# A table of slots made by one-hot products instead of scatters, and closing sums loaded in eighths

## The chip, the core and the metric

The kernel runs on one core of a Trainium2 chip. A core has five engines with queues of their own: TensorE (PE; its weight loads are listed as PEld), VectorE (DVE), ScalarE (ACT), GpSimd (POOL) and SyncE (SP), which here only starts DMAs. Engines wait for one another by semaphores, written out by hand in this kernel. Each engine takes its instructions in order. DMAs that GpSimd starts are in one DMA queue (q0, "software_dynamic"), those of SyncE in another (q1); all run on the core's 16 DMA engines. The metric is the time of one execution in microseconds (us), lower is better.

## The reference, cut to what matters

```python
x = x + conv_block(ln_c(x), ...)          # pixel shuffle, Mamba scan, pixel unshuffle
t = to_tokens(x)                          # 2304 tokens of 512 channels
xf = ln_t(t)
scores = softmax(xf @ gate_w.T)           # 8 experts
topk_w, topk_idx = top_k(scores, 2)
topk_w = topk_w / (sum(topk_w) + 1e-20)
combine = sum(one_hot(topk_idx, 8) * topk_w[..., None], axis=1)
y = sum over e of combine[:, e] * ((silu(xf @ w1[e]) * (xf @ w3[e])) @ w2[e])
shared = (silu(xf @ sw1) * (xf @ sw3)) @ sw2
x = from_tokens(t + y + shared)
```

All is float32. x is 4 images of 512 channels and 24 x 24 pixels; an expert has 512 x 1024 weights in w1 and w3 and 1024 x 512 in w2.

## The kernel before

**Scan** (0 to about 1310 us). The first part, with the scan, is done in 24 chunks (`NCH`) of 96 pixels (`CP`), 6 per image (`JC`). A chunk's normalised tokens go to the DRAM tensor `xrows`, its gate logits to the tile `Lg`, where token 96*g + p stands at partition p and column g.

**Tiles** (from about 1310 us). The experts work in tiles of 128 tokens: first 18 tiles (`SHT`) of all tokens in order with the shared expert's weights, tiles 0 to 17, then up to 43 tiles (`RTT`) of tokens sorted by expert, tiles 18 to 60. In a tile t TensorE does (lines 1433 to 1481): the up-projections (`up`, line 1444), the transposes of the next tile's tokens (`x_transpose`, line 1426), the down-projection of tile t-1 (`down`, line 1456), and the transposes of the activations (`act_transpose`, line 1467, into banks 5 and 6). VectorE does two gates per tile (`gate`, lines 1139 and 1142) and two copies of the transposed activations (`actT_copy`, line 1148), which come when TensorE is already in the next tile's up-projections. ScalarE does two silus, a copy of transposed tokens and a copy of the result. SyncE loads tokens from `xrows` and stores results to `yrows`; it waits for `r_done` once, behind tile 7's store, before it loads the first routed expert's weights.

**Routing.** It runs on VectorE between its parts of tiles 1 to 6, as chains in which each instruction waits for the one before (`link`). Two choices (s = 0, 1) for each of 24 columns g give 48 columns. `places` (line 1086) gives each token and choice its place; a place is 43 tiles' worth of 128 slots. GpSimd (lines 561 to 573) then scatters the pairs (token, weight) of these 48 columns, 96 rows of 8 bytes each, into the DRAM tensor `slots`, loads it back as `tab` [128, 43, 2], and casts its tokens into `tabi`. Empty slots keep what a store at the program's start (line 320) has put there: a spare token and the weight 0. `tabi` names the rows that a routed tile gathers and adds to; `tab[..., 1]` is the weight in the routed gates. `take_counts` (line 1078) fetches two products of counts that TensorE does in tile 4 (`counts`, line 1412), between its down-projection and its transposes: TensorE then waits for `r_cp`, since bank 5 and 6 are used by both. `tables` (line 1117) gives each tile its expert's number and ends with `r_done`. The scratch of all this lies in `WS1`, the buffer into which the first routed expert's weights go later.

**Loops.** The tiles stand partly one by one and partly in loops on each engine: TensorE's first loop takes tiles 5 to 16 (line 1503), VectorE's tiles 6 to 17 (line 1170), ScalarE's tiles 3 to 16 (line 858).

**End.** When all is added into `yrows`, SyncE loads it in four pieces of one image (line 403), [96, 6, 512] each, into `ysum`. TensorE transposes each of the 24 chunks (line 1525), VectorE adds it to X (line 1181), and SyncE stores half images (line 408, [512, 288] each), 8 in all, each as soon as three chunks are added (`c_x`).

The wait for the four loads and the loads themselves:

```python
sp.wait_ge(t_yps, NT)
sp.wait_ge(s_w, 32 + 48 * E)
for b in range(B):
    sp.dma_start(ysum[b], yrows[b * PIX:(b + 1) * PIX, :].rearrange("(j q) c -> q j c", j=JC)).then_inc(c_ld[b], 16)
```

Of the kernel before, what the change touches and what calls it, by code (L numbers as in the profile page):

```python
# [5 lines left out]
def bass_metaformer_mamba_moe_kernel(nc, x, token, in_w, conv_w, conv_b, xp_w, dtp_w, dtp_b,  # L6
# [3 lines left out]
    ds = bass.ds  # L10
# [41 lines left out]
    slots = nc.dram_tensor("slots", (P * RTT, 2), fp32, kind="Internal").ap()  # L52
# [4 lines left out]
    with ctx:  # L57
# [14 lines left out]
        dsti = sb("dsti", [CP, 2, NCH], i32)  # L72
        pk = sb("pk", [CP, 2, NCH, 2])
        tab = sb("tab", [P, RTT, 2])
        tabi = sb("tabi", [P, RTT], i32)
# [83 lines left out]
        s_zero, s_slots = sem("spare_rows_written"), sem("slots_preset")  # L159
# [49 lines left out]
        r_place = sem("r_places_known")  # L209
        r_sc, r_tab, r_idx = sem("r_slots_scattered"), sem("r_slots_loaded"), sem("r_slot_tokens_cast")  # L210
# [11 lines left out]
        c_ld = [sem(f"c_sum_loaded{b}") for b in range(B)]  # L222
# [14 lines left out]
        ysum = [WALL[0:CP, b * JC * C:(b + 1) * JC * C].rearrange("p (j c) -> p j c", j=JC) for b in range(B)]  # L237

        rt = [WS1[0:CP, k * NCH * E:(k + 1) * NCH * E] for k in range(6)]
        cmp3 = WS1[0:CP, 2048:2048 + NCH * E * E]  # L240
# [3 lines left out]
        tileno = sb("tileno", [CP, RTT], i32)  # L244
        small = WS1[0:CP, 4096:4096 + 8 * RTT].rearrange("p (a t) -> p a t", a=8)
# [42 lines left out]
        def _(sp):  # L288
# [31 lines left out]
            sp.dma_start(slots.rearrange("(p t) a -> p (t a)", p=P), tab[:, :, :].rearrange("p t a -> p (t a)")).then_inc(s_slots, 16)  # L320
# [77 lines left out]
            sp.wait_ge(t_add[0], 16 * ((RTT + 1) // 2))  # L398
            sp.wait_ge(t_add[1], 16 * (RTT // 2))
            sp.wait_ge(t_yps, NT)  # L400
            sp.wait_ge(s_w, 32 + 48 * E)
            for b in range(B):
                sp.dma_start(ysum[b], yrows[b * PIX:(b + 1) * PIX, :].rearrange("(j q) c -> q j c", j=JC)).then_inc(c_ld[b], 16)
# [10 lines left out]
        def _(pool):  # L414
# [8 lines left out]
            pool.iota(tabi[:, :], pattern=[[0, RTT]], base=TOK, channel_multiplier=1)  # L423
            pool.iota(dsti[:, :, :], pattern=[[0, 2], [CP, NCH]], base=0, channel_multiplier=1)
            pool.memset(tab[:, :, 1], 0.0)
# [7 lines left out]
            pool.iota(tileno[:, :], pattern=[[1, RTT]], base=0, channel_multiplier=0)  # L433
            for q in range(3):
                pool.wait_ge(s_const, 5 + q)
                if q == 0:
                    pool.tensor_copy(tab[:, :, 0], tabi[:, :])
                    pool.tensor_copy(pk[:, :, :, 0], dsti[:, :, :])
# [134 lines left out]
            pool.wait_ge(r_idx, 1)  # L573
# [295 lines left out]


        @block.vector
        def _(v):
# [164 lines left out]
            q4i = smalli2[:, :]  # L1037
            til, end, base, one8 = (small[:, a, 0:E] for a in range(1, 5))
# [27 lines left out]
            def weights_of_the_two():  # L1066

                for s in range(2):
                    link(nv.tensor_scalar(q4, q2, float(s), None, ALU.is_equal))
                    link(nv.tensor_tensor(q4, q4, q1, ALU.mult))  # L1070
                    link(nv.reduce_sum(pk[:, s, :, 1], g3(q4), AX.X))
                link(nv.tensor_tensor(mx, pk[:, 0, :, 1], pk[:, 1, :, 1], ALU.add))
                link(nv.tensor_scalar(mx, mx, 1e-20, None, ALU.add))
                link(nv.reciprocal(mx, mx))
                for s in range(2):
                    link(nv.tensor_tensor(pk[:, s, :, 1], pk[:, s, :, 1], mx, ALU.mult))
# [9 lines left out]
            def places():  # L1086
# [30 lines left out]
            def tables():  # L1117

                tf, et = small[:, 5, 0:RTT], small[:, 6, 0:RTT]
                link(nv.tensor_copy(tf, tileno[:, :]))  # L1120
                c2 = cmp3[:, 0:RTT * E].rearrange("p (t e) -> p t e", e=E)
                link(nv.tensor_tensor(c2, end.unsqueeze(1).to_broadcast([CP, RTT, E]),
                                      tf.unsqueeze(2).to_broadcast([CP, RTT, E]), ALU.is_le))
# [10 lines left out]
            def gate(t, q, routed):  # L1134
# [3 lines left out]
                if routed:  # L1138
                    nv.scalar_tensor_tensor(out=act[q], in0=sil[q], scalar=tab[:, ds(t - SHT, 1), 1], in1=bank[2 + q][:, :],  # L1139
# [32 lines left out]
            v.wait_ge(r_tab, 16)  # L1172
# [12 lines left out]
        def _(pe):  # L1185
# [231 lines left out]

            def x_transpose(t, k, routed=False):
# [52 lines left out]
            def tile(t, k, routed, behind=True, ahead=True, after_routed=None, with_counts=False, next_routed=None):  # L1471
# [31 lines left out]
            with pe.Fori(2, SHT // 2 - 1) as t2:  # L1503
# [13 lines left out]
            for g in range(NCH):  # L1517
                b, j = g // JC, g % JC
                if j == 0:
                    pe.wait_ge(c_ld[b], 16)  # L1520
# [3 lines left out]
                for r in range(RR):  # L1524
                    last = te.transpose(bank[g % 8][:, r * CP:(r + 1) * CP], ysum[b][:, j, r::RR], ident[0:CP, 0:CP])
# [26 lines left out]
```

## Time and profile before

| | |
|---|---|
| median of 3 runs | 2761.46 us (2761.09 to 2761.72) |
| profiled execution | 2760.87 us |
| its span, first to last instruction | 2758.8 us |
| busy: PE, DVE, ACT, POOL | 2427.9 (88%), 1382.3 (50%), 1016.1 (37%), 1169.1 (42%) us |
| mean granted TensorE clock | 0.965 |
| chain of waits, by engine | PE 52%, DVE 27%, issue 10%, ACT 4%, DMA 4% |

The profiled execution is 2.1 us longer than its span and 0.6 us below the median. A busy share is a mean over stages with different limits: in the scan VectorE is busy in nine tenths of the time and more, behind it TensorE. The chain follows the work that ended last back to what released it. "issue" is time in which an engine waited for nothing that the profile shows. A weight load (PEld) runs beside the products. In a row, out<-in name the tiles written and read; an x at its end is the number of instructions that it merges.

### The profile page before, as it was taken

How to read it: one execution, taken by the hardware profiler on the slowest of the kernel's cores; microseconds unless marked ns; L12 is line 12 of the kernel's file. 1: busy time of each engine (PE TensorE's matmuls, PEld its weight loads, DVE VectorE, ACT ScalarE, POOL GpSimd, SP SyncE). 2: the span in 40 equal slices, each digit the busy share in tenths (PEclk: the TensorE clock that was granted, in tenths of full speed). 3: DMA queues.
4: the chain of work that ended last, by engine and by line, in shares of the span. 5: the costliest groups of instructions: out<-in, count | busy, mean ns of one | idle time of the engine just before them, and what ended most of it. 6: DMA issues, size and time to landing. Idle time of an engine off the chain costs nothing.

```text
span 2758.8 us, 27751 instructions
## 1 busy us (share of the span) xinstructions
PE 2427.9 (88%) x7648; PEld 1253.6 (45%) x7649; DVE 1382.3 (50%) x1726; ACT 1016.1 (37%) x1971; POOL 1169.1 (42%) x992
## 2 busy tenths in 40 slices
PE   5788888887887888887996999999999999999995
PEld 3344444444544444443442444444444444444443
DVE  1899999998999999998130111111111111111112
ACT  3776776776676776763200001011010110110100
POOL 2778788787788788786015000011111111111110
PEclk7999999999999999999997999999999999999997
DMA  4122222222122222222000300223131331331116
GB/s 163 52 64 69 67 67 64 67 67 70 59 65 69 67 66 67 64 67 84 24 23 17 114 23 27 81 52 114 23 114 26 119 114 23 114 107 30 23 24 148
DMA packets 69261, 186.04 MB, mean 67 GB/s; under 512 B 10080, under 2 KB 15304, under 8 KB 66336
## 3 DMA queue, kind: packets, MB, share of 16 engines
q1 hardware_dynamic: 57424, 160.06, 17.5%
q0 software_dynamic: 11728, 24.73, 4.9%
q8 instruction: 43, 0.70, 0.1%
q14 instruction: 66, 0.54, 0.1%
HBM read 158.14 MB, written 26.62 MB: 67 GB/s over the span
## 4 chain that ended last, share of the span: by engine, by line
PE 52%; DVE 27%; issue 10%; ACT 4%; DMA 4%; POOL 1%; DVEq 1%; SPq 0%; POOLq 0%; ACTq 0%
PE pair L1444 27%; DVE WALL L1010 17%; PE single L1456 16%; DVE pair L993 9%; PE pair L1322 2%; DMA u<-xrows,gix 2%; PE pair L1223 2%; PE single L1228 1%; ACT WALL L765 1%; PE pair L1426 1%; PE pair L1467 1%; PE single L1467 1%; DMA WALL<-yrows 1%; DMA u<-xrows 1%; DVEq L271 1%
## 5 line engine op out<-in xcount | busy, mean ns | idle before, releaser
L1444 PE MATMUL pair<-WALL,z 128*128 (+1 forms) x1952 | 850.8, 594 | 2.2 <-ACT z L813 2.2
L534 POOL TENSOR_TENSOR WALL<-WALL 128x768 f32<-128x768 f32 x384 | 696.8, 1817 | 240.9 <-DVE WALL L1010 221.1
L1010 DVE TENSOR_TENSOR_SCAN WALL<-WALL,carry,pair 128x384 f32<-128x384 f32 x640 | 613.4, 1000 | 20.6 <-ACT WALL L765 4.2
L1322 PE MATMUL pair<-WALL,ident 128*128 128x384 f32 x1536 | 570.7, 497 | 1.6 <-DVE pair L993 1.5
L1444 PEld LDWEIGHTS pair<-WALL,z 128*128 128x128 f32 x1952 | 367.1, 191 | 442.2 <-issue 440.6
L765 ACT ACTIVATE WALL<-dt,An 128x384 f32<-128x384 f32 x768 | 425.3, 607 | 75.5 <-DVE WALL L1010 57.1
L993 DVE TENSOR_TENSOR pair<-dtu,pair 128x768 f32<-128x768 f32 x384 | 368.7, 960 | 54.2 <-POOL dtu L465 17.4
L819 ACT ACTIVATE dt<-pair 128x512 f32<-128x512 f32 x122 | 73.0, 598 | 855.8 <-PE pair L1444 801.8
L1322 PEld LDWEIGHTS pair<-WALL,ident 128*128 128x128 f32 x1536 | 290.2, 195 | 132.5 <-issue 16.8
L1139 DVE SCALAR_TENSOR_TENSOR dtu<-dt,tab,pair 128x512 f32<-128x512 f32 x86 | 64.3, 748 | 549.0 <-ACT dt L819 549.0
L1315 PE MATMUL pair<-S,sel 96*128 96x384 bf16 x384 | 130.2, 340 | 166.0 <-DVE pair L993 162.1
L1456 PE MATMUL single<-WALL,absx 128*128 (+1 forms) x488 | 226.5, 605 | 17.2 <-issue 16.1
L1148 DVE COPY absx<-pair 128x512 f32<-128x512 f32 x61 | 42.2, 692 | 392.5 <-PE pair L1467 384.6
L1456 PE MATMUL single<-WALL,relx 128*128 (+1 forms) x488 | 223.4, 599 | 9.7 <-issue 9.7
L596 POOL DMA_INDIRECT yrows<-expx,aix x22 | 35.0, 1592 | 355.6 <-ACT expx L830 320.4
L1315 PEld LDWEIGHTS pair<-S,sel 96*128 96x128 bf16 x384 | 41.3, 108 | 303.8 <-DVE pair L993 298.3
L596 POOL DMA_INDIRECT yrows<-onex,aix x21 | 33.2, 1582 | 314.6 <-ACT onex L830 297.4
L1456 PEld LDWEIGHTS single<-WALL,relx 128*128 128x128 f32 x488 | 93.6, 192 | 130.2 <-issue 130.2
L1228 PE MATMUL single<-seq,Wu 128*128 128x384 f32 x384 | 145.7, 505 | 5.2 <-POOL seq L498 4.0
L1142 DVE TENSOR_TENSOR dtu<-dt,pair 128x512 f32<-128x512 f32 x36 | 24.8, 688 | 241.5 <-ACT dt L819 202.3
L1456 PEld LDWEIGHTS single<-WALL,absx 128*128 128x128 f32 x488 | 89.6, 193 | 111.8 <-issue 111.8
L582 POOL COPY gix<-tabi 128x1 int32 (+1 forms) x43 | 29.9, 695 | 247.3 <-PE pair L1426 247.3
(224 smaller groups left out, 2189.7 us busy)
## 6 DMA issues: line engine op xcount, KB each, us to landing
WALL<-crows SPq DMA_DIRECT2D x192, 384.0 KB, 3.5
WALL<-in_L_ffn_w_dram SPq DMA_DIRECT2D x24, 2048.0 KB, 13.8
X<-in_x_dram SPq DMA_DIRECT2D x4, 1152.0 KB, 6.7
xrows<-rows SPq DMA_DIRECT2D x24, 192.0 KB, 3.7
u<-xrows SPq DMA_DIRECT2D x18, 256.0 KB, 2.8
WALL<-yrows SPq DMA_DIRECT2D x4, 1152.0 KB, 15.5
out_dram<-X SPq DMA_DIRECT2D x8, 576.0 KB, 10.4
WALL<-in_L_ffn_sw_dram SPq DMA_DIRECT2D x2, 2048.0 KB, 17.2
```

Of the source, the lines that this page charges most:

```text
L534: pool.tensor_tensor(hC[m], hs[:, (NS * j + n) % HRING, :, :], Cs[G % 3][:, n % CG, :].unsqueeze(1).to_broadcast([P, HALF, T]), ALU.mult). ...
L596: pool.indirect_dma_start(out=yrows, out_offset=bass.IndirectOffsetOnAxis(ap=aix[:, k:k + 1], axis=0), in_=yout[k], in_offset=None, comput ...
L765: a = nsc.activation(dA[(NS * j + n) % AHEAD][:, h, :], dt[k][:, h, :], ACT.Exp, scale=An[:, h, n:n + 1])
L819: nsc.activation(sil[q], bank[q][:, :], ACT.Silu).then_inc(t_silu, 1)
L993: nv.tensor_tensor(Dt[:, :, 0:T], dtu[k][:, :, :], Bb[n % 2][:, 0:T].unsqueeze(1).to_broadcast([P, HALF, T]), ALU.mult).then_inc(m_dBu, 1)
L1010: scan = nv.tensor_tensor_scan(hs[:, m, h, :], dA[(NS * j + n) % AHEAD][:, h, :], Dt[:, h, 0:T], init, ALU.mult, ALU.add)
L1139: nv.scalar_tensor_tensor(out=act[q], in0=sil[q], scalar=tab[:, ds(t - SHT, 1), 1], in1=bank[2 + q][:, :], op0=ALU.mult, op1=ALU.mult).the ...
L1228: last = mm((M0, M1)[h][:, 0:T], Wu[:, h, tap, :], seq[k][:, tap:tap + T], start=(tap == 0), stop=(tap == TAPS - 1))
L1315: mm(Bb[n % 2][:, 0:T], sel[:, n, :], S[j % 2][:, :], start=True, stop=True).then_inc(m_B, 1)
L1322: last = mm(Yt[:, h, 0:T], ident[:, :], hC[n % RING][:, h, :], start=(n == 0), stop=(n == NS - 1))
L1444: last = mm(bank[2 * w + q][:, :], xT[k][:, r, :], WALL[:, ds(off + (w * RR * I + r * I + q * 512), 512)], start=(r == 0), stop=(r == RR - 1))
L1456: last = mm(bank[7][:, :], actT[c // 4][:, c % 4, :], WALL[:, ds(off + (2 * RR * I + c * C), C)], start=(c == 0), stop=(c == IK - 1))
```

## The change

The DRAM tensor `slots`, its preset, the 48 scatters, the load of `tab` and the cast are removed. In their place VectorE makes, for each choice s, a one-hot of each token's slot within a tile, `onehot[s]` [96, 24, 128], and a one-hot of its tile, `vals[s]` [96, 24, 2, 43], once multiplied by the token's number (less 2304, `TOK`) and once by its weight (`slot_table`, 8 instructions). TensorE sums `onehot[s][:, g, :]` transposed times `vals[s][:, g, :]` over all 48 pairs of g and s into bank 5 (`slots_of_tiles`, a product of [96 x 128] with [96 x 86] each). VectorE copies the weights into `tabw` and the tokens, plus a spare token's number for each slot, into `tabi` (`take_slots`). So an empty slot gets the spare token and the weight 0. `places` ends in the slot, the tile and the value as floats. For this TensorE's tiles 5 and 6 and VectorE's tile 6 are taken out of the loops, and `tables` moves behind tile 6.

The closing sums are loaded by ScalarE, at the end of its program, in 8 pieces of [96, 3, 512]; from the fourth on each waits for the one three before it.

```diff
-            pool.wait_ge(r_place, 1)
-            pool.wait_ge(s_slots, 16)
-            for g in range(NCH):
-                for s in range(2):
-                    pool.indirect_dma_start(
-                        out=slots, out_offset=bass.IndirectOffsetOnAxis(ap=dsti[:, s, g:g + 1], axis=0),
-                        in_=pk[:, s, g, :], in_offset=None).then_inc(r_sc, 16)
-
-            pool.wait_ge(r_sc, 16 * 2 * NCH)
-            pool.dma_start(tab[:, :, :].rearrange("p t a -> p (t a)"), slots.rearrange("(p t) a -> p (t a)", p=P)).then_inc(r_tab, 16)
-            pool.wait_ge(r_tab, 16)
-            pool.tensor_copy(tabi[:, :], tab[:, :, 0]).then_inc(r_idx, 1)
-            pool.wait_ge(r_idx, 1)
+            pool.wait_ge(r_tab, 1)
...
+            for q in range(2 * B):
+                if q >= 3:
+                    sc.wait_ge(c_ld[q - 3], 16)
+                nsc.dma_start(ysum[q], yrows[q * JH * CP:(q + 1) * JH * CP, :].rearrange("(j p) c -> p j c", j=JH))\
+                   .then_inc(c_ld[q], 16)
...
-                    link(nv.tensor_copy(dsti[:, s, :], mx))
-                    link(nv.tensor_scalar(q4i, dsti[:, s, :], P.bit_length() - 1, None, ALU.logical_shift_right))
-                    link(nv.tensor_scalar(mx, mx, float(RTT), None, ALU.mult))
-                    link(nv.scalar_tensor_tensor(out=dsti[:, s, :], in0=q4i, scalar=-float(P * RTT - 1), in1=mx,
-                                                 op0=ALU.mult, op1=ALU.add))
-                nv.memset(small[:, 7, :], 0.0).then_inc(r_place, 1)
+                    link(nv.tensor_copy(q4i, mx))
+                    link(nv.tensor_scalar(q4i, q4i, P.bit_length() - 1, None, ALU.logical_shift_right))
+                    link(nv.tensor_copy(hi[s], q4i))
+                    link(nv.scalar_tensor_tensor(out=pos[s], in0=hi[s], scalar=-float(P), in1=mx, op0=ALU.mult, op1=ALU.add))
+                    link(nv.scalar_tensor_tensor(out=val[s], in0=ids[:, :], scalar=-float(TOK), in1=pos[s],
+                                                 op0=ALU.add, op1=ALU.subtract))
...
+            def slot_table():
+
+                for s in range(2):
+                    link(nv.tensor_tensor(onehot[s], iof[:, :].unsqueeze(1).to_broadcast([CP, NCH, P]),
+                                          pos[s].unsqueeze(2).to_broadcast([CP, NCH, P]), ALU.is_equal))
+                    which, weight = vals[s][:, :, 0, :], vals[s][:, :, 1, :]
+                    link(nv.tensor_tensor(which, iof[:, 0:RTT].unsqueeze(1).to_broadcast([CP, NCH, RTT]),
+                                          hi[s].unsqueeze(2).to_broadcast([CP, NCH, RTT]), ALU.is_equal))
+                    link(nv.tensor_tensor(weight, which, wgt[:, s, :].unsqueeze(2).to_broadcast([CP, NCH, RTT]), ALU.mult))
+                    nv.tensor_tensor(which, which, val[s].unsqueeze(2).to_broadcast([CP, NCH, RTT]), ALU.mult)\
+                      .then_inc(r_oh, 1)
+
+            def take_slots():
+
+                v.wait_ge(r_sps, 1)
+                nv.tensor_copy(tabw[:, :], bank[5][:, RTT:2 * RTT])
+                nv.tensor_scalar(tabi[:, 0:RTT], bank[5][:, 0:RTT], spare[:, 0:1], None, ALU.add).then_inc(r_tab, 1)
...
             tile(5)
+            slot_table()
+            tile(6, take_slots)
             tables()
-            with v.Fori(6, SHT) as t:
+            with v.Fori(7, SHT) as t:
...
+            def slots_of_tiles():
+
+                pe.wait_ge(r_oh, 2)
+                for s in range(2):
+                    for g in range(NCH):
+                        last = mm(bank[5][:, 0:2 * RTT], onehot[s][:, g, :], vals[s][:, g, :, :].rearrange("p a t -> p (a t)"),
+                                  start=(s == 0 and g == 0), stop=(s == 1 and g == NCH - 1))
+                last.then_inc(r_sps, 1)
...
+                if with_slots:
+                    pe.wait_ge(t_aT, 2 * t)
+                    slots_of_tiles()
+                    pe.wait_ge(r_tab, 1)
                 act_transpose(t)
```

How the order of instructions changes, at three places. The first is TensorE behind the counts of tile 4: the end of tile 4, and tiles 5 and 6 (before).

```order
L1467 MATMUL single<-ident,dtu 128x128 x4
L1503 UNCONDITIONAL_BRANCH
L1503 ISA
L1441 ISA
L1444 MATMUL pair<-WALL,z 128x512 x16
L1422 ISA
L1426 MATMUL pair<-ident,u 128x128 x4
L1452 ISA
L1452 REGISTER_ALU
L1456 MATMUL single<-WALL,absx 128x512 x4
```

The same place in the changed program, from tile 6's up-projections on:

```order
L1469 MATMUL pair<-WALL,z 128x512 x16
L1451 MATMUL pair<-ident,u 128x128 x4
L1481 MATMUL single<-WALL,absx 128x512 x4
L1481 MATMUL single<-WALL,relx 128x512 x4
L1439 MATMUL pair<-WALL 128x86 x48
L1492 MATMUL pair<-ident,dtu 128x128 x4
L1492 MATMUL single<-ident,dtu 128x128 x4
L1534 UNCONDITIONAL_BRANCH
L1534 ISA
L1466 ISA
```

Before, TensorE enters its loop (line 1503) with tile 5; now it enters it (line 1534) behind tile 6, and the 48 products stand between tile 6's down-projection and its transposes.

The second is VectorE behind tile 5's two copies (absx and relx hold the transposed activations, dtu the gated ones, iof the numbers 0 to 127), in the changed program:

```order
L1162 COPY absx<-pair 128x512
L1162 COPY relx<-single 128x512
L1117 TENSOR_TENSOR WALL<-iof,WALL 96x3072
L1120 TENSOR_TENSOR WALL<-iof,WALL 96x24x43
L1122 TENSOR_TENSOR WALL<-WALL,wgt 96x24x43
L1123 TENSOR_TENSOR WALL<-WALL 96x24x43
...
L1156 TENSOR_TENSOR dtu<-dt,pair 128x512 x2
L1129 COPY tabw<-pair 128x43
L1130 TENSOR_SCALAR tabi<-pair,spare 128x43
L1162 COPY absx<-pair 128x512
L1162 COPY relx<-single 128x512
L1136 TENSOR_TENSOR WALL<-WALL,iof 96x344
```

Before, the tables stood behind tile 5's copies; now the eight instructions of the one-hots stand there (four of them shown, the other four are the same), tile 6's gates behind them, and the tables behind tile 6's copies.

The third is the end of SyncE's program before:

```order
L396 DMA WALL<-in_L_ffn_w_dram 128x4096 x2
L396 DMA WALL<-in_L_ffn_w_dram 128x8x512
L403 DMA WALL<-yrows 96x6x512 x4
L408 DMA out_dram<-X 512x1x288 x8
L57 UNCONDITIONAL_BRANCH
```

and that of ScalarE's now (expx holds a tile's result):

```order
L805 ACTIVATE dt<-pair 128x512 x2
L816 ACTIVATE onex<-single 128x512
L816 ACTIVATE expx<-single 128x512
L863 DMA WALL<-yrows 96x3x512 x8
L56 UNCONDITIONAL_BRANCH
```

The loads have moved from SyncE, where the stores follow them, to the end of ScalarE's program, behind its last copy.

## Rows read from the trace of the kernel before

**Rows 1.** Instructions in time, TensorE, 1428 to 1510 us (start, length, engine, line, [idle before <- releaser])
```profile
1428.34 13.90 PE L1444 MATMUL pair<-WALL,z 128*128 128x512 f32 x32
...
1449.38 0.60 PE L1467 MATMUL pair<-ident,dtu 128*128 128x128 f32 x4
...
1450.26 13.90 PE L1444 MATMUL pair<-WALL,z 128*128 128x512 f32 x32
...
1466.18 0.27 PE L1426 MATMUL pair<-ident,u 128*128 128x128 f32 x1 [1.81 <-issue]
...
1509.53 2.74 PE L1444 MATMUL pair<-WALL,z 128*128 128x512 f32 x6
```

**Rows 2.** Instructions in time, GpSimd, the first and the last of the 48 scatters
```profile
1437.41 1.05 POOL L565 DMA_INDIRECT slots<-pk,dsti  x1 [99.21 <-DVE WALL L1114]
...
1495.27 0.92 POOL L565 DMA_INDIRECT slots<-pk,dsti  x1 [0.31 <-issue]
```

**Rows 3.** Instructions in time, ScalarE and VectorE, behind the stall
```profile
1499.87 0.60 ACT L819 ACTIVATE dt<-pair 128x512 f32<-128x512 f32 x1 [49.61 <-issue]
...
1500.59 0.69 DVE L1142 TENSOR_TENSOR dtu<-dt,pair 128x512 f32<-128x512 f32 x1 [39.06 <-issue]
```

**Rows 4.** Windows (stretch, us, busy of each engine, clock, DMA share, GB/s), the stall
```profile
1464.00:1505.00 41.00, 13.44 (x18) 4.43 (x17) 0.69 (x1) 0.76 (x2) 25.07 (x29) 0.55 0.02 2
```

**Rows 5.** Waits of TensorE, 1510 to 2720 us (sum, times, longest)
```profile
PE single L1456 <- issue: 1.5, 6, 0.5
```

**Rows 6.** Instructions in time, end of the program, loads, first transposes, first store
```profile
2722.09 2.72 SPq L403 DMA_DIRECT2D WALL<-yrows  x4
...
2729.84 3.48 PE L1525 MATMUL pair<-ident,WALL 96*128 96x96 f32 x20 [14.08 <-DMA WALL<-yrows]
...
2732.65 0.67 SPq L408 DMA_DIRECT2D out_dram<-X  x1
```

**Rows 7.** Windows, end of the program: the loads, then the stores
```profile
2724.00:2744.00 20.00, 10.70 (x63) 10.12 (x64) 8.00 (x15) 0.00 (x0) 0.00 (x0) 0.50 1.06 231
2745.00:2756.00 11.00, 4.76 (x29) 4.17 (x27) 4.44 (x8) 0.00 (x0) 0.00 (x0) 0.50 1.09 372
```

**Rows 8.** Chain of waits in order of time, the last load (start, length, what)
```profile
2723.57 22.18 DMA WALL<-yrows
```

**Rows 9.** Instructions in time, TensorE, four short fp32 products, twice
```profile
1293.81 0.97 PE L1290 MATMUL single<-gT,WALL 128*96 128x8 f32 x8
...
1294.64 0.32 PE L1315 MATMUL pair<-S,sel 96*128 96x384 bf16 x1
...
1332.62 1.03 PE L1223 MATMUL single<-WALL,meanw 128*128 128x96 f32 x8
1333.48 0.60 PE L1426 MATMUL pair<-ident,u 128*128 128x128 f32 x4
```

**Rows 10.** Instructions in time, the counts between tiles 4 and 5
```profile
1426.09 0.49 PE L1416 MATMUL single<-WALL,one 96*96 96x192 f32 x2
1426.61 0.35 DVE L1081 COPY WALL<-pair 96x192 f32<-96x192 f32 x1 [6.64 <-PE single L1416]
...
1427.00 0.35 DVE L1082 COPY WALL<-single 96x192 f32<-96x192 f32 x1
1427.41 0.66 PE L1467 MATMUL pair<-ident,dtu 128*128 128x128 f32 x4 [0.83 <-DVE WALL L1082]
...
1428.77 0.68 DVE L1148 COPY relx<-single 128x512 f32<-128x512 f32 x1
```

**Rows 11.** VectorE's prices: two from instructions in time, one group of the page
```profile
1384.54 0.35 DVE L1059 TENSOR_TENSOR WALL<-WALL 96x192 f32<-96x192 f32 x1
...
1432.54 0.61 DVE L1103 TENSOR_TENSOR WALL<-WALL 96x192 f32<-96x192 f32 x1
...
L993 DVE TENSOR_TENSOR pair<-dtu,pair 128x768 f32<-128x768 f32 x384 | 368.7, 960 | 54.2 <-POOL dtu L465 17.4
```

**Rows 12.** DMA issues of the page (tile, queue, count, KB each, us to landing)
```profile
xrows<-rows SPq DMA_DIRECT2D x24, 192.0 KB, 3.7
```

More of the change, by code:

```diff
@@ L71, in bass_metaformer_mamba_moe_kernel @@
         gT = sb("gT", [P, RR, E])
[L72 to L75, printed above, removed]
+        ids = sb("ids", [CP, NCH])
+        wgt = sb("wgt", [CP, 2, NCH])
+        iof = sb("iof", [CP, P])
+        spare = sb("spare", [P, 1])
+        tabw = sb("tabw", [P, RTT])
+        tabi = sb("tabi", [P, P + 1], i32)
         gix = sb("gix", [P, 2], i32)
@@ L220, in bass_metaformer_mamba_moe_kernel @@
         t_add = [sem("t_y_added0"), sem("t_y_added1")]
-        c_ld = [sem(f"c_sum_loaded{b}") for b in range(B)]
+        c_ld = [sem(f"c_sum_loaded{q}") for q in range(2 * B)]
         c_ps, c_x = sem("c_transposed"), sem("c_added")
@@ L235, in bass_metaformer_mamba_moe_kernel @@
         yout = [flat(expx)[:, 0:512], flat(onex)[:, 0:512]]
-        ysum = [WALL[0:CP, b * JC * C:(b + 1) * JC * C].rearrange("p (j c) -> p j c", j=JC) for b in range(B)]
+        JH = JC // 2
+        ysum = [WALL[0:CP, q * JH * C:(q + 1) * JH * C].rearrange("p (j c) -> p j c", j=JH) for q in range(2 * B)]
         rt = [WS1[0:CP, k * NCH * E:(k + 1) * NCH * E] for k in range(6)]
-        cmp3 = WS1[0:CP, 2048:2048 + NCH * E * E]
+        cmp3 = WS1[0:CP, 1152:1152 + NCH * E * E]
         tri = sb("tri", [CP, CP])
@@ L243, in bass_metaformer_mamba_moe_kernel @@
         low = sb("low", [CP, E, E])
-        tileno = sb("tileno", [CP, RTT], i32)
-        small = WS1[0:CP, 4096:4096 + 8 * RTT].rearrange("p (a t) -> p a t", a=8)
+        small = WS1[0:CP, 2688:2688 + 8 * RTT].rearrange("p (a t) -> p a t", a=8)
+        onehot = [WS1[0:CP, 3072 + s * NCH * P:3072 + (s + 1) * NCH * P].rearrange("p (g q) -> p g q", g=NCH) for s in range(2)]
+        vals = [WS1[0:CP, o:o + NCH * 2 * RTT].rearrange("p (g a t) -> p g a t", g=NCH, a=2) for o in (9216, 0)]
+        place = WS1[0:CP, 11328:11328 + 6 * NCH].rearrange("p (a g) -> p a g", a=6)
+        c2s = WS1[0:CP, 11520:11520 + RTT * E]
         smalli = sb("smalli", [CP, E], i32)
@@ L396, in _ @@
                     sp.dma_start(dst, src).then_inc(s_w, 16)
[L398 to L403, printed above, removed]
             for b in range(B):
@@ L422, in _ @@
             pool.memset(yd[:, :, :], 0.0).then_inc(s_const, 1)
-            pool.iota(tabi[:, :], pattern=[[0, RTT]], base=TOK, channel_multiplier=1)
-            pool.iota(dsti[:, :, :], pattern=[[0, 2], [CP, NCH]], base=0, channel_multiplier=1)
-            pool.memset(tab[:, :, 1], 0.0)
+            pool.iota(smalli2[:, :], pattern=[[CP, NCH]], base=0, channel_multiplier=1)
+            pool.iota(tabi[:, P:P + 1], pattern=[[0, 1]], base=TOK, channel_multiplier=1)
+            pool.iota(tabi[:, 0:P], pattern=[[1, P]], base=0, channel_multiplier=0)
             pool.wait_ge(s_const, 4)
@@ L1037, in _ @@
             q4i = smalli2[:, :]
+            hi, pos, val = ([place[:, 2 * a + s, :] for s in range(2)] for a in range(3))
             til, end, base, one8 = (small[:, a, 0:E] for a in range(1, 5))
@@ L1138, in gate @@
                 if routed:
-                    nv.scalar_tensor_tensor(out=act[q], in0=sil[q], scalar=tab[:, ds(t - SHT, 1), 1], in1=bank[2 + q][:, :],
+                    nv.scalar_tensor_tensor(out=act[q], in0=sil[q], scalar=tabw[:, ds(t - SHT, 1)], in1=bank[2 + q][:, :],
                                             op0=ALU.mult, op1=ALU.mult).then_inc(t_act, 1)
@@ L1469, in act_transpose, with tile @@
                     last.then_inc(t_aps, 1)
-            def tile(t, k, routed, behind=True, ahead=True, after_routed=None, with_counts=False, next_routed=None):
+            def tile(t, k, routed, behind=True, ahead=True, after_routed=None, with_counts=False, next_routed=None, with_slots=False):
                 up(t, k, routed)
@@ L1502, in _ @@
             tile(4, 0, False, with_counts=True)
-            with pe.Fori(2, SHT // 2 - 1) as t2:
+            tile(5, 1, False)
+            tile(6, 0, False, with_slots=True)
+            with pe.Fori(3, SHT // 2 - 1) as t2:
                 tile(2 * t2 + 1, 1, False)
@@ L1524, in _ @@
                 for r in range(RR):
-                    last = te.transpose(bank[g % 8][:, r * CP:(r + 1) * CP], ysum[b][:, j, r::RR], ident[0:CP, 0:CP])
+                    last = te.transpose(bank[g % 8][:, r * CP:(r + 1) * CP], ysum[q][:, j, r::RR], ident[0:CP, 0:CP])
                 last.then_inc(c_ps, 1)
```

37 lines of the change are left out of this document (19 added, 18 removed).

## The prediction

> **What bounds the kernel now.** I read the chain of waits first. From 1316 us on it consists almost wholly of TensorE: one tile of 128 tokens after another. So nothing counts there that does not hold TensorE back. I then listed TensorE's instructions in order of time and looked for tiles that are longer than the usual one. Tile 5 starts its up-projections at 1428.34, tile 6 at 1450.26: 21.92 us for a tile [rows 1]. Tile 7 should start at 1472.18, but starts at 1509.53. Tile 6 is thus 37.35 us too long, the largest single loss behind the scan.
>
> What holds it: in the stretch from 1464 to 1505 TensorE is busy for 13.4 of 41 us, with 18 instructions, at a mean granted clock of 0.55 (1.00 is 2.4 GHz, 0.50 is 1.2) [rows 4]. The gaps, as the one of 1.81 us at 1466.18, are marked "issue": the engine waited for nothing that the profile shows [rows 1]. ScalarE and VectorE stand still in the same stretch, ScalarE for 49.6 us, VectorE for 39.1, both marked "issue" as well [rows 3]. Beside it lies one thing that happens only here: GpSimd issues 48 scatters, from 1437.41 to 1496.2, one every 1.23 us [rows 2]. The three engines run on at about 1500 to 1505, when the scatters are through. From 1510 to 2720 TensorE's gaps marked "issue" sum to 1.5 us [rows 5], though the code in between has jumps and loops of the same kind. I take the scatters as the cause, through something that the trace does not name (the fetching of code beside them would fit).
>
> The second place is the end. Between the first load of the closing sums (issued at 2722.09) and the end of the span (2758.8) lie 36.7 us. Four loads are issued at once, the first image's transposes begin at 2729.84, and its first store is issued at 2732.65 [rows 6]. The DMA engines are busy all the time: from 2724 to 2744 they move 231 GB/s, from 2745 to 2756 372 GB/s [rows 7]. Since loads and stores share SyncE's queue, the first stretch is the loads (4.72 MB) and the second the stores (4.72 MB). The chain ends on the load that lands at 2745.74, 23.65 us after the first issue [rows 6, 8].
>
> **The change, part by part.**
>
> *The scatters go.* The 48 scatters, the load of the table, its cast and the preset of the slots are removed. They cost GpSimd 60 us that nobody else needs; on the path lies only the stall, **-37.35 us**. What is late next in tile 6 is VectorE's or TensorE's new work, below.
>
> *48 products on TensorE,* between tile 6's down-projection of tile 5 and its transposes, on the path in full, since TensorE takes its instructions in order. An fp32 product shows as two matmul instructions. Four products with 96 columns and 128-column weights are the x8 at 1332.62; the next instruction begins at 1333.48, so 0.86 us / 8 = 0.1075 us for each. Four products with only 8 columns take 0.83 / 8 = 0.104 us [rows 9], so the number of columns hardly matters below 96, and 86 lie between. 96 x 0.104 to 0.1075 = 10.0 to 10.3 us; I take 10.3.
>
> *A new wait on TensorE:* it then waits until VectorE has copied the table out of the bank, as the bank is the one that tile 6's transposes write. Queued behind it are these transposes, and VectorE's copies behind those. The same pattern stands two tiles earlier with the counts: the second group's products begin at 1426.09, VectorE starts at 1426.61, and 0.80 us later, after two copies of 0.35 us, TensorE goes on [rows 10]. Here the copies have 43 columns instead of 192, so it is less than that: 0.25 from the last product to VectorE and 0.65 behind it, 0.9 together (bounds 0.6 and 1.1). Products and wait are **+11.2 us** (10.6 to 11.4).
>
> *VectorE's one-hots,* eight instructions behind tile 5's copies. The price grows with the elements per partition: 192 take 0.35 us, 768 take 0.96 [rows 11], 1.06 ns for each further element. So 3072 elements take 3.40 us and 1032 take 1.24; two sets of 3.40 + 3 x 1.24 with some 0.04 us between instructions are 14.6 us. They start when tile 5's copies are through. Behind the counts the second copy ends 2.04 us after TensorE's first transpose (1429.45 against 1427.41) [rows 10]; tile 5's first transpose is at 1449.38 [rows 1], so the start is 1451.4 and the end 1466.0. TensorE asks for them when tile 6's down-projection ends, 21.04 us after the tile's start as in tile 5 (1449.38 - 1428.34), at 1471.3. They are hidden by 5.3 us: **0**. Tile 6's gates wait behind them on VectorE until about 1467.5, but TensorE reads them only after the products, at about 1482. If the cover is gone, each us over 5.3 counts in full.
>
> *Places and tables.* The places get one instruction more for each of the two choices and lose a memset, about 0.3 us of VectorE ahead of tile 5's gates, which TensorE needs 12 us later: 0. The tables move behind tile 6, about 2 us ahead of tile 7's first gate; SyncE reads their end only after tile 7's store, more than a tile later: 0. GpSimd's wait for the table ends before its first gather, which waits for the transposes of tile 17 anyway: 0. The constants at the start are other small ones of the same number, and one DMA fewer: 0.
>
> *The end.* The sums come in 8 loads of 576 KB from ScalarE's queue, where nothing else is queued any more; three are in flight, and SyncE's queue holds stores alone. The first landing is earlier by half an image, 0.59 MB / 231 GB/s = 2.6 us, and so is the first store. What that is worth depends on whether stores take time from the loads. If they do not, the last landing stays at 23.65 us; then follow 2.81 us (first transpose to first store in the trace [rows 6]) and one store alone. A 192 KB store lands in 3.7 us [rows 12]; 0.39 MB more at 372 GB/s make 4.8. Sum 31.3 against 36.7: -5.4 us. If each us of a store is a us less for loads, five of the eight stores (1.59 us each) go ahead of the last landing: 23.65 + 8.0 + 2.8 + 4.8 = 39.2, +2.5 us; with six it is +4. For this time-sharing speaks that the engines are busy in full already; for the other end, that the loads move 231 GB/s in the same busy time in which stores move 372, so that something other than the engines (they write 96 partitions only) slows them, beside which stores may pass. I take the middle, **-1.5 us**. The Trainium skill, "DMA: Bandwidth & Descriptors", section "Issuing engines are not separate DMA queues", says that DMAs of several engines run on the same 16 DMA engines and interleave, so that a second issuing engine saves only issue time; by this rule the end is the +2.5 us one and the whole sum 2737.8.
>
> **The sum.** The profiled execution took 2760.87 us (2758.8 of span); the median of the runs is 0.6 us higher. 2760.87 - 37.35 + 11.2 - 1.5 = 2733.2; with the 0.6 us, **2733.8 us**.
>
> **Rivals.** *The stall is not the scatters' (slower).* Tile 5 is where TensorE enters a loop before; the changed kernel enters it at tile 7. If the jump cost the time, it would be paid there: -37.35 falls away, 2760.87 + 11.2 - 1.5 + 0.6 = 2771.2 us. The kernel turns slower once more than 27.7 of the 37.35 us stay. Against it: TensorE enters the loop at tile 5 and stalls in the middle of tile 6, three engines with loops of different starts stop together, and the later loops show 1.5 us [rows 3, 5]. The Trainium skill, "Runtime: NRT & Kernel Launch", section "Instruction fetch mechanics", says that a taken branch breaks the sequential prefetch of code and forces a fetch before execution goes on; rows 5 show no such cost elsewhere. *The one-hots become the bound.* If the broadcast operands cost as the strided one did (0.61 instead of 0.35 us for 192 elements [rows 11]), 14.6 becomes 25.4 us, the end is 1476.8, and TensorE waits 5.5 us: 2739.3. *The end goes to one of its bounds:* 2729.9 or 2737.8 (2739.3 with six stores). *The change doesn't do what it says:* nothing in it lets the table be read earlier than it is written, and no old scatter is left, so this gets no chance of its own.
>
> **How the numbers follow.** Forecast with the end anywhere between its bounds, 2729 to 2738: 0.78. One-hots or products dearer, 2738 to 2744: 0.10. A third of the stall stays, about 2746: 0.03. The whole stall stays: 0.05. Below 2729: 0.04. The range that holds 8 in 10, with the bounds of the end and part of the second case, is 2727 to 2742. A measurement of this kernel tells about 0.2% (5.5 us) from no change: faster 0.93, the same 0.02, slower 0.05.
>
> **What would show it.** Right: tile 7 starts its up-projections about 11 us late, not 37; no gaps marked "issue" in tile 6; the 96 matmuls span 10 to 10.5 us at the full clock; VectorE's eighth instruction ends 5 us before them. At the end, first transposes 5 us after the first load's issue, and 34 to 36 us from there to the end. Wrong: "issue" gaps at tiles 6 to 8, a wait of TensorE for VectorE's one-hots, or an end longer than 37 us.

## The result, and the profile after

| | before | changed |
|---|---|---|
| median of 6 runs | 2761.27 us (2760.30 to 2761.72) | 2733.18 us (2731.60 to 2735.52) |
| profiled execution, its span | 2760.87, 2758.8 us | 2730.50, 2728.6 us |
| mean granted TensorE clock | 0.965 | 0.975 |

The ratio of the medians is 0.990 (95% interval 0.9887 to 0.9912): 28.1 us less.

TensorE in time, from tile 5 to tile 7 of the changed kernel (start, length, engine, line, [idle before <- releaser]); it answers to [rows 1]:

```profile
1430.30 13.90 PE L1469 MATMUL pair<-WALL,z 128*128 128x512 f32 x32
...
1452.21 13.90 PE L1469 MATMUL pair<-WALL,z 128*128 128x512 f32 x32
1465.95 0.60 PE L1451 MATMUL pair<-ident,u 128*128 128x128 f32 x4
1466.38 3.60 PE L1481 MATMUL single<-WALL,absx 128*128 128x512 f32 x8
1469.82 3.60 PE L1481 MATMUL single<-WALL,relx 128*128 128x512 f32 x8
1473.25 10.85 PE L1439 MATMUL pair<-WALL 96*128 96x86 f32 x96
1484.57 0.66 PE L1492 MATMUL pair<-ident,dtu 128*128 128x128 f32 x4 [0.47 <-DVE tabi L1130]
...
1485.50 13.90 PE L1469 MATMUL pair<-WALL,z 128*128 128x512 f32 x32
```

No "issue" gap is left. From tile 5's start to tile 7's are 55.20 us, two plain tiles (2 x 21.92) and 11.36 us; before it was 81.19. VectorE in the same stretch, in answer to [rows 11] (the first and the last of the one-hots, the gates, the copies of the table):

```profile
1453.18 3.35 DVE L1117 TENSOR_TENSOR WALL<-iof,WALL 96x3072 f32<-96x3072 f32 x1
1456.56 1.23 DVE L1120 TENSOR_TENSOR WALL<-iof,WALL 96x1032 f32<-96x1032 f32 x1
...
1466.15 1.23 DVE L1123 TENSOR_TENSOR WALL<-WALL 96x1032 f32<-96x1032 f32 x1
1467.30 1.27 DVE L1156 TENSOR_TENSOR dtu<-dt,pair 128x512 f32<-128x512 f32 x2
1484.14 0.20 DVE L1129 COPY tabw<-pair 128x43 f32<-128x43 f32 x1 [15.56 <-PE pair L1439]
1484.26 0.25 DVE L1130 TENSOR_SCALAR tabi<-pair,spare 128x43 int32<-128x43 f32 x1
```

The one-hots end at 1467.38, 5.87 us before TensorE's products begin.

The end in time, loads, first transposes and first store, in answer to [rows 6]:

```profile
2701.35 4.53 PE L1556 MATMUL pair<-ident,WALL 96*128 96x96 f32 x24 [10.97 <-DMA WALL<-yrows]
2702.30 1.84 DVE L1197 TENSOR_TENSOR X<-X,pair 128x384 f32<-128x384 f32 x3 [19.25 <-PE pair L1556]
2704.17 0.67 SPq L406 DMA_DIRECT2D out_dram<-X  x1
```

The first load is issued at 2696.50. So the first transposes come 4.85 us behind it (7.75 before), the first store 7.67 us (10.56), and the end of the span 32.1 us (36.7). Windows of the same stretch, in answer to [rows 7] (the columns are those of rows 4: busy time of each engine, clock, DMA share, GB/s):

```profile
2698.00:2710.00 12.00, 8.20 (x46) 7.32 (x47) 5.56 (x11) 0.00 (x0) 0.00 (x0) 0.50 1.03 258
2712.00:2718.00 6.00, 3.68 (x22) 3.10 (x21) 2.77 (x5) 0.00 (x0) 0.00 (x0) 0.50 1.06 384
2720.00:2726.00 6.00, 1.74 (x11) 1.44 (x10) 1.66 (x3) 0.00 (x0) 0.00 (x0) 0.50 1.09 372
```

The last transposes still wait for a load at 2719.54, so in the second of these windows loads and stores run together: 384 GB/s, where the first window, loads but for its last microsecond, has 258 and loads alone made 231 before.

The 30.2 us by which the two spans differ split as follows. Up to tile 0's up-projections the changed kernel is 2.1 us later (1318.19 against 1316.11), although nothing is changed there but small constants. Tiles 0 to 4 are alike within 0.2. Tiles 5 and 6 give 26.0 us, the tiles from 7 to the first load's issue 1.6, the end 4.6.

### The profile page after: what moved, and what is told of

Same layout as the page of the kernel before. It is cut to its first block, busy times and chain, and to the rows that moved or that the text cites. A ratio compares the mean times of both kernels' runs of the same rounds, so it can differ in the third digit from the quotient of the medians.

```text
span 2728.6 us, 27894 instructions
## 1 busy us (share of the span) xinstructions
PE 2429.6 (89%) x7744; PEld 1263.8 (46%) x7745; DVE 1396.9 (51%) x1736; ACT 1016.0 (37%) x1971; POOL 1125.4 (41%) x942
## 4 chain that ended last, share of the span: by engine, by line
PE 53%; DVE 27%; issue 9%; ACT 4%; DMA 4%; POOL 1%; DVEq 1%; SPq 0%; ACTq 0%; POOLq 0%
PE pair L1469 27%; DVE WALL L1006 17%; PE single L1481 15%; DVE pair L989 9%; PE pair L1338 3%; DMA u<-xrows,gix 2%; PE pair L1239 2%; PE single L1244 1%; PE pair L1451 1%; ACT WALL L751 1%; PE pair L1492 1%; PE single L1492 1%; DMA WALL<-yrows 1%; DMA u<-xrows 1%; DVEq L276 1%
## 5 line engine op out<-in xcount | busy, mean ns | idle before, releaser
L1153 DVE SCALAR_TENSOR_TENSOR dtu<-dt,tabw,pair 128x512 f32<-128x512 f32 x86 | 64.3, 747 | 549.0 <-ACT dt L805 549.0
L1006 DVE TENSOR_TENSOR_SCAN WALL<-WALL,h,pair 128x384 f32<-128x384 f32 x128 | 122.7, 1000 | 4.2 <-DVE pair L989 1.0
```

The source lines that it names most:

```text
L1006: scan = nv.tensor_tensor_scan(hs[:, m, h, :], dA[(NS * j + n) % AHEAD][:, h, :], Dt[:, h, 0:T], init, ALU.mult, ALU.add)
L1153: nv.scalar_tensor_tensor(out=act[q], in0=sil[q], scalar=tabw[:, ds(t - SHT, 1)], in1=bank[2 + q][:, :], op0=ALU.mult, op1=ALU.mult).then_ ...
```

## The experiments

The theory: the stall of 37.35 us is made by the scatters, and the end gains because the stores no longer queue behind the loads. The rivals: the stall is made by TensorE's and VectorE's entry into their loops; the end gains by smaller pieces, or hardly at all. Runs of before beside these spread from 2757.9 to 2764.9 us (27 of them), so a difference of 2 us in the total tells little, and for the end the traces are read.

**The scatters back, beside the new table.** GpSimd's part of the edit (`dsti` holds rows 43 apart from token to token):

```diff
+            pool.wait_ge(r_place, 1)
+            for g in range(NCH):
+                for s in range(2):
+                    pool.indirect_dma_start(
+                        out=slots[s], out_offset=bass.IndirectOffsetOnAxis(ap=dsti[0:CP, g:g + 1], axis=0),
+                        in_=iof[0:CP, 2 * g:2 * g + 2], in_offset=None).then_inc(r_sc, 16)
+            pool.wait_ge(r_sc, 16 * 2 * NCH)
             pool.wait_ge(r_tab, 1)
```

> The changed kernel, and beside it GpSimd issues 48 scatters of 96 rows of 8 bytes again, from the moment at which the places are known, into two scratch tensors that nobody reads; nobody but GpSimd waits for them. Theory (the scatters hold the other engines): the gaps marked 'issue' come back on TensorE, VectorE and ScalarE in tile 6 or 7, the time is 2733.2 + 37 = about 2770 us (2760 to 2775). Rival (the entry of the loops at tiles 5 and 6 made the stall, and it is gone because the loops now start at tile 7 or because it needs both): no gaps, 2733 us, within 3.

Measured: 2764.03 us (10 runs, 2761.15 to 2767.61), 30.9 more than the changed kernel. TensorE in time, in the products:

```profile
1473.26 5.82 PE L1451 MATMUL pair<-WALL 96*128 96x86 f32 x51
1480.22 0.46 PE L1451 MATMUL pair<-WALL 96*128 96x86 f32 x2 [1.14 <-issue]
...
1502.11 0.30 PE L1451 MATMUL pair<-WALL 96*128 96x86 f32 x1 [2.49 <-issue]
1504.91 0.30 PE L1451 MATMUL pair<-WALL 96*128 96x86 f32 x1 [2.50 <-issue]
...
1509.11 4.99 PE L1451 MATMUL pair<-WALL 96*128 96x86 f32 x22 [0.19 <-issue]
```

The scatters ran from 1439.80 to 1503.73. The loops are entered at tile 7, and yet the gaps are back. They fall on whatever TensorE does then, here the products, and leave single matmuls up to 2.8 us apart. TensorE's gaps are marked "issue" again; of the other two engines each has a late instruction, marked "remote" here (VectorE's at 1457.47, ScalarE's at 1463.33). Nobody but GpSimd waits for these scatters, so no data that somebody needs explains the stall.

**The loops of the changed kernel in the kernel before.**

```diff
+            tile(5, 1, False)
+            tile(6, 0, False)
-            with pe.Fori(2, SHT // 2 - 1) as t2:
+            with pe.Fori(3, SHT // 2 - 1) as t2:
...
+            tile(6)
-            with v.Fori(6, SHT) as t:
+            with v.Fori(7, SHT) as t:
```

> The kernel before, scatters and all, with TensorE's tiles 5 and 6 and VectorE's tile 6 taken out of the loops, as the changed kernel has it; nothing else. Theory (scatters): the stall stays, 2761.3 us within 4. Rival (loop entry): the stall of 37.35 us goes, 2724 us; or it moves to tile 8 with the same length, 2761 us, with TensorE's gaps some 44 us later than in before although the scatters are where they were.

Measured: 2762.65 us (10 runs, ratio 1.0002, interval 0.9993 to 1.0011). TensorE in time:

```profile
1452.16 13.90 PE L1445 MATMUL pair<-WALL,z 128*128 128x512 f32 x32
1468.87 0.27 PE L1427 MATMUL pair<-ident,u 128*128 128x128 f32 x1 [2.81 <-issue]
...
1510.32 4.03 PE L1445 MATMUL pair<-WALL,z 128*128 128x512 f32 x9
```

Tile 7 starts 58.16 us after tile 6, 36.24 too late, at the same place as before. The loop rival falls. The Trainium skill, "Runtime: NRT & Kernel Launch", section "Instruction fetch mechanics", lets a taken branch force a fetch of code where its target is not in the stretch already fetched; TensorE shows no gap at its loop's entry, neither at tile 5 (before) nor at tile 7 (here).

**What it is about the scatters.** Four more variants of the changed kernel, each with other work of GpSimd at the same place, each run once.

With 24 scatters (`for s in range(1)`):

> The changed kernel with 24 scatters beside it instead of the 48 of the run with all (one of the two choices left out), again read by nobody. In the run with 48 the first gaps come 24 to 39 us after the first scatter, and the delay is 31 us. If each scatter adds its share of the delay: 15 us, about 2749 us. If a queue fills up first (of instructions fetched ahead, or of the scatters' rows) and the engines only stop once it is full: the 24 take 29 us, so hardly anything, 2733 to 2740 us.

Measured: 2730.63 us, no "issue" gap of TensorE between 1440 and 1560. The time that is lost is thus no share per scatter. Two of the 24 took 2.96 us instead of 0.92, so there were two pauses in the row, which makes the test a little less clean than it was meant to be. And the other engines are held here too. VectorE's second copy and ScalarE's next silu (an ACTIVATE), in this run:

```profile
1452.96 0.69 DVE L1174 COPY relx<-single 128x512 f32<-128x512 f32 x1 [2.59 <-issue]
1462.23 0.60 ACT L816 ACTIVATE dt<-pair 128x512 f32<-128x512 f32 x1 [12.31 <-remote]
```

and in the changed kernel, where the copy follows the one before it without a gap:

```profile
1452.58 0.68 DVE L1162 COPY relx<-single 128x512 f32<-128x512 f32 x1
1459.36 0.60 ACT L805 ACTIVATE dt<-pair 128x512 f32<-128x512 f32 x1 [7.14 <-PE pair L1469]
```

So they come 2.7 and 5.2 us late, but TensorE does not wait for either.

With 48 scatters of 16 rows (`ap=dsti[0:16, g:g + 1]`, `in_=iof[0:16, ...]`):

> The changed kernel with 48 scatters beside it, each of 16 rows instead of 96, so as many instructions of GpSimd but a sixth of the rows. If the rows (their descriptors or packets) make the delay: no more than a sixth of 31 us, 2733 to 2739 us. If it is the issue of a scatter by GpSimd, whatever its size: about 2764 us, as with 96 rows.

Measured: 2763.85 us, tile 7 at 1517.77, which is 91.58 us behind tile 5 (1426.19) instead of 55.20, so 36.4 us late. A sixth of the rows makes the same stall, so it is not the bytes. The packets of GpSimd's DMA queue between 1430 and 1520, with 96 rows and with 16 (packets, MB, share of the engines):

```profile
q0 software_dynamic: 1536, 0.04, 1.2%
q0 software_dynamic: 1536, 0.01, 0.8%
```

They are as many, 32 for a scatter, so this run does not tell the issuing from the packets. A crowd on the DMA engines it is not: they are busy for 2% in the stall [rows 4].

With 48 memsets, no DMA:

```diff
+            pool.wait_ge(r_place, 1)
+            for k in range(2 * NCH):
+                pool.memset(sel[:, 0:11, :], 0.0).then_inc(r_sc, 1)
+                pool.wait_ge(r_sc, k + 1)
```

> The changed kernel with 48 memsets of GpSimd, some 1.2 us each, in the place of the 48 scatters and for the same 60 us; no DMA. If a busy GpSimd (its own code, or a port that it shares with VectorE) makes the delay: 2740 to 2764 us with gaps marked 'issue'. Theory (the scatters' DMA makes it): no gaps, 2733 us within 3.

Measured: 2729.73 us, no gaps. The memsets kept GpSimd busy for 63.6 us, so a GpSimd that is busy with memsets is not it.

With 48 scatters of 96 rows and a pause ahead of each:

```diff
+                    for k in range(2):
+                        pool.memset(sel[:, :, :], 0.0).then_inc(r_pz, 1)
+                        pool.wait_ge(r_pz, 4 * g + 2 * s + k + 1)
                     pool.indirect_dma_start(
```

> The changed kernel with all 48 scatters of 96 rows, but two memsets of GpSimd (3.6 us) ahead of each, so that they come every 5 us instead of every 1.23 and last until about 1680 us. If each scatter costs the engines the same 0.65 us (31 us / 48) wherever it stands: 2764 us. If the engines stop only where scatters follow one another without a pause: no gaps, 2733 us within 3.

Measured: 2734.24 us, no gaps of TensorE, and VectorE and ScalarE are not late either; the scatters ran from 1444.67 to 1680.47, one every 5 us. GpSimd in time:

```profile
1440.72 3.66 POOL L568 MEMSET sel<- 96x2048 bf16 x2 [99.41 <-DVE WALL L1127]
1444.67 1.05 POOL L570 DMA_INDIRECT slots<-iof,dsti  x1 [0.29 <-POOL sel L568]
1445.72 3.68 POOL L568 MEMSET sel<- 96x2048 bf16 x2
1449.68 0.93 POOL L570 DMA_INDIRECT slots<-iof,dsti  x1 [0.28 <-POOL sel L568]
```

So the stall needs many scatters issued without a pause. In the kernel before, in the run with other loops, with the end alone and with 16 rows TensorE's first gap begins 24.2 to 27.0 us after the first scatter (behind some 21 of them); in the run with the scatters back, where two of the first 20 were slowed, it begins 39.3 us after. VectorE is late sooner: in all these runs and with 24 scatters a copy that is due 12.2 to 14.7 us after the first scatter comes 2.7 to 10.2 us late. Two things stay open: at which pitch between 1.23 and 4.9 us the stall begins, and whether other DMAs issued by GpSimd would do the same.

**The pauses in the kernel before.** If that is so, neither one-hots nor products are needed. The kernel before with its scatters, its loops and the real places, the pauses of the last diff, and the new end:

> The kernel before with its 48 scatters and its loops, two memsets of GpSimd (3.7 us) ahead of each scatter, and the changed kernel's end; no one-hots and no products. If scatters hold the other engines only where they follow one another without a pause, the stall of 37.35 us goes without the 11.4 us of products and their wait: 2733.2 - 11.4 = 2721.8 us (2719 to 2725), tile 7's up-projections some 43.8 us behind tile 5's. The table is then ready only at about 1682 us, against the first gather at about 1683 us; if that is too late, TensorE waits for the first gathered tile and the time is up to 2735. Rival (in this kernel, with the real places, the pauses do not help): 2758 us as with the end alone.

Measured: 2721.51 us (4 runs, 2718.36 to 2722.72), ratio 0.9851 (0.9834 to 0.9867): 40 us less than before and 11.7 less than the changed kernel. TensorE and GpSimd in time:

```profile
1430.36 13.90 PE L1452 MATMUL pair<-WALL,z 128*128 128x512 f32 x32
1452.27 13.90 PE L1452 MATMUL pair<-WALL,z 128*128 128x512 f32 x32
1474.19 13.90 PE L1452 MATMUL pair<-WALL,z 128*128 128x512 f32 x32
```

```profile
1674.95 0.60 POOL L568 DMA_DIRECT2D tab<-slots  x1 [1.40 <-DMA slots<-pk,dsti]
1677.21 0.21 POOL L570 CAST tabi<-tab 128x43 int32<-128x43 f32 x1 [1.66 <-DMA tab<-slots]
1677.62 0.19 POOL L580 COPY gix<-tabi 128x1 int32<-128x1 int32 x1 [0.20 <-POOL tabi L570]
```

Tiles 5 and 6 take 21.91 and 21.92 us. The table comes at 1677.4, 38 us ahead of the transposes of the first gathered tokens (1715.33). This is the fastest version that was run.

**Each part alone.** The table of slots with the old end (SyncE's four loads put back):

> The table of slots alone: the changed kernel with the old end (four loads of one image each from SyncE's queue, ahead of the stores). Theory (the end gave 4.6 us, as the trace's 32.1 against 36.7 us from the first load's issue to the end): 2733.2 + 4.6 = 2737.8 us, and 36.7 us from the first load's issue to the end of the span. Rival (the end gave the 1.5 us of the prediction and the rest is variation between executions): 2734.7 us.

Measured: 2733.54 us (4 runs, 2732.52 to 2735.78, ratio 0.9902, 0.9887 to 0.9918), 35.4 us from the first load's issue to the end, so nearer to the rival's 2734.7 than to 2737.8. The end alone, in the kernel before:

> The end alone: the kernel before with its scatters, and the closing sums loaded by ScalarE in 8 half images, three in flight. Theory: 2761.3 - 4.6 = 2756.7 us; 32.1 us from the first load's issue to the end of the span, stores and loads moving 375 to 390 GB/s together from the first store on. Rival: -1.5, 2759.8 us. If the two parts add, this gain and that of the table alone sum to the 28.1 us of the whole change within 1 us.

Measured: 2758.58 us (11 runs, ratio 0.9992, 0.9983 to 1.0001), 33.0 us at the end. By the medians the end gives 0.4 us in the one pair and 2.9 in the other; the totals don't settle it. Nor do the parts add up as expected: 27.9 and 2.9 make 30.8, not 28.1 within 1. The traces are steadier: the three with the old end take 36.7 (before), 36.4 and 35.4 us, the eight with the new one 31.8 to 34.1, 32.9 in the mean. By them the end's gain is 3.2 us, and the table's is the 26.0 us of tiles 5 and 6.

**What makes the end shorter.** Three variants of the changed kernel's end. The eighths on SyncE's queue, ahead of the stores:

```diff
+            for q in range(2 * B):
+                sp.dma_start(ysum[q], yrows[q * JH * CP:(q + 1) * JH * CP, :].rearrange("(j p) c -> p j c", j=JH))\
+                   .then_inc(c_ld[q], 16)
```

> The changed kernel with its 8 loads of half images on SyncE's queue, all issued ahead of the stores, as the four loads were before. Theory (the end gains because the stores have a queue without loads in front): 35 to 37 us from the first load's issue to the end of the span, 231 GB/s until all loads have landed and then 372, about 2736.7 us. Rival (the smaller first piece makes the gain, as the first store starts earlier): 32 to 33 us.

Measured: 34.6 us (2732.26 us, 2731.84 to 2733.17). Windows of it:

```profile
2698.00:2710.00 12.00, 7.65 (x43) 6.77 (x44) 5.10 (x10) 0.00 (x0) 0.00 (x0) 0.50 1.06 258
2710.00:2714.00 4.00, 3.69 (x22) 3.10 (x21) 3.15 (x6) 0.00 (x0) 0.00 (x0) 0.50 1.06 250
2718.00:2726.00 8.00, 2.08 (x13) 1.78 (x12) 2.33 (x5) 0.00 (x0) 0.00 (x0) 0.50 1.09 372
```

The first store is issued at 2704.43, but the rate stays at 250 GB/s until 2714: the stores wait behind the loads of their queue, as the theory had it. Yet with the smaller pieces alone the end is 1.6 us shorter than the mean of the old ones. Four whole images, issued by ScalarE instead of SyncE:

> The changed kernel with four loads of whole images, as before, but issued by ScalarE. Theory (own queue): the first store waits for a whole image, 2.6 us longer than with halves, but stores pass beside loads: 32 to 34 us from the first load's issue to the end, about 2733.5 us. Rival (it takes halves): 35 to 37 us, about 2736.7 us.

Measured: 34.4 us (2732.34 us, 2732.09 to 2733.46). Windows of it:

```profile
2698.00:2710.00 12.00, 5.65 (x34) 5.36 (x35) 3.88 (x7) 0.00 (x0) 0.00 (x0) 0.50 1.07 248
2714.00:2718.00 4.00, 3.46 (x22) 3.17 (x20) 3.27 (x6) 0.00 (x0) 0.00 (x0) 0.50 1.06 373
```

Here the rate goes up while the last load is still on its way (the last transposes wait for it until 2718.68), but the first store comes only at 2706.34. With the own queue alone the end is 1.8 us shorter. Neither rival wins: by these numbers each half of the edit gives about half. But there is one trace for each, and the old ends differ among themselves by 1.3 us, the new ones by 2.3, so the split is rough. All eight loads in flight (without the wait for the load three before):

> The changed kernel without the wait for the load three before, so that all 8 loads of half images are in flight at once on ScalarE's queue. If the limit of three matters (loads in flight share the rate, so that the first would land late): the first transposes start later than 4.85 us after the first issue, and the end is longer than 33 us. If loads are served in the order of the queue: as the changed kernel, 32 to 33 us, 2733.2 us within 2.

Measured: 32.5 us, first transposes 4.97 us after the first issue (2730.94 us, 2729.88 to 2733.57). The limit of three makes no difference that these traces tell.

## Why the prediction came out as it did

*The stall, -37.35.* Right, in size and cause. The gaps of [rows 1, 3, 4] are gone and tiles 5 and 6 cost what was forecast; putting the scatters back brings 30.9 us back, moving the loops changes nothing, and pausing the scatters takes the stall away. One reading was off: VectorE's 39.1 us end 0.12 us behind ScalarE's silu (1500.47 and 1500.59) [rows 3], and the run with the other loops names this wait "ACT dt", so VectorE waited for ScalarE there; of ScalarE's 49.6 us some 7.1 are its usual gap at that place. Which resource the scatters take from the other engines was left open in the prediction ("would fit" the fetching of code), and no run shows it. The two queues that the profile calls "instruction" moved one packet each between 1430 and 1512, and two and one in the changed kernel, so a crowd of code packets it is not; a fetch that starts late would not be seen there.

*The products and their wait, +11.2.* Measured 11.36, which is luck in part, as two errors cancel: the 96 matmuls take 10.85 us instead of 10.3 (0.113 each, where rows 9 gave 0.104 to 0.1075), and the wait for VectorE's copies is 0.47 instead of 0.9.

*The one-hots, 0.* Right: 14.20 us instead of 14.6, hidden by 5.87 instead of 5.3. The broadcast operands cost no more than plain ones. *Places, tables, constants and the new wait of GpSimd, 0:* no wait of TensorE names them.

*The end, -1.5.* This is the term that was mis-sized. The profiled pair shows -4.6, all traces -3.2. The step that failed is "I take the middle": time-sharing was given as much weight as its opposite because the DMA engines were "busy in full already". They show a share of 1.0 to 1.1 at 258 GB/s and at 384 alike, so the busy share did not say that nothing more could pass; the other argument of the same step, that something else slows these loads and stores may pass beside it, is nearer to what the windows show. Stores are not free either. The last load of the chain, in the changed kernel and in the run with the eighths on SyncE (start, length):

```profile
2710.46 9.04 DMA WALL<-yrows
2699.25 16.67 DMA WALL<-yrows
```

It lands 23.0 us after the first issue where stores run beside it, and 19.9 where they wait behind it (one trace each). Behind the landing follow 9.1 us in the changed kernel, where 7.6 were forecast (2.8 and 4.8). By the rule of the Trainium skill, "DMA: Bandwidth & Descriptors", section "Issuing engines are not separate DMA queues", as the prediction applied it, the end would be 2.5 us longer. That transfers of two issuers interleave agrees with the 384 GB/s; that a second issuer saves no more than issue time fits less well, since with four loads moved to ScalarE and nothing else the stores pass beside the last load (373 GB/s) and the end takes 34.4 us, in one trace, for 35.4 to 36.7.

*The total.* 2733.8 against 2733.18 is closer than the steps are, and that is luck. With the products as measured and the end of the profiled pair, the sum would be 2730.3, and 2730.5 was the profiled execution (the 2.1 us lost ahead of tile 0 and the 1.6 gained behind tile 7 nearly cancel); the median lies 2.7 us above that. The forecast of 34 to 36 us from the first load to the end was wrong (32.1), that of the first transposes at 5 us right (4.85). The changed kernel's runs spread over 3.9 us, and those of before over 7.0 in the later comparisons. Part of that is visible ahead of tile 0, whose up-projections start between 1315.3 and 1319.4 in the traces of these kernels, whatever was changed; why was not looked into.

## What to carry to other kernels

Where several engines stand still at once with "issue" ahead of them, look for what runs on the engine that doesn't, and test it by pausing it before replacing it: here two memsets ahead of each scatter gave 40 us together with the new end, the new table and its products, with the same end, 28. A DMA busy share of 1 is no sign that a second stream can't pass: here it stood beside 231, 258, 372 and 384 GB/s. Loads and the stores that depend on them are worth trying on different queues, in pieces small enough that the first store starts early; here both together gave some 3 us.

## What the runs showed of the hardware that was not expected

Where GpSimd issued 48 indirect DMAs in a row, one every 1.15 to 1.23 us, TensorE came down to about one matmul in 2.8 us, from some 21 of them on (later where two of the first 20 were slowed) until 4 to 9 us after the last, whether a DMA had 96 rows or 16. VectorE and ScalarE were held as well, and sooner: a copy was late some 13 us after the first DMA, and ScalarE's silu in the kernel before came 42.5 us late (1499.87 [rows 3], where 7.1 us behind its last instruction is usual). With 24 DMAs (two of them slowed) these two came 2.7 and 5.2 us late and TensorE lost nothing; 48 at a pitch of 4.9 us delayed none of the three.

VectorE in turn delays GpSimd's issuing. In the run with the scatters back beside the one-hots, GpSimd and VectorE in time:

```profile
1458.31 3.91 POOL L566 DMA_INDIRECT slots<-iof,dsti  x1 [0.30 <-issue]
...
1466.31 2.96 POOL L566 DMA_INDIRECT slots<-iof,dsti  x1 [0.30 <-issue]
```

```profile
1458.08 3.34 DVE L1129 TENSOR_TENSOR WALL<-iof,WALL 96x3072 f32<-96x3072 f32 x1
...
1465.13 3.35 DVE L1129 TENSOR_TENSOR WALL<-iof,WALL 96x3072 f32<-96x3072 f32 x1
```

The two scatters that meet the long compares take 3.91 and 2.96 us instead of 0.92, and both end 0.8 us behind the compare. The Trainium skill, "SBUF — State Buffer", section "SBUF: two separate sides", says that GpSimd writes the descriptors of its DMAs through a pair of ports that it shares with VectorE, and that a VectorE instruction with two inputs in SBUF can hold this pair for its whole length against a GpSimd instruction that reads SBUF. These rows agree; that it is the port they don't show.
